# A four-stage transformer kernel on eight cores: new step orders on all engines, and the carry flags loaded behind the projection weights

**Trace summary.** The page is one execution under the profiler, slowest core; times in us unless marked ns, Lnnn a source line. Parts: engine busy times, 40 slices in busy tenths (PEclk is TensorE's granted clock), DMA queues, the critical chain, the costliest instruction groups (busy, mean ns, idle before and its releaser), DMA issues.

```text
span 273.0 us, 3624 instructions; the slowest of 8 cores (259.3 to 273.0 us)
## 1 busy us (share of the span) xinstructions
PE 249.9 (92%) x963; PEld 154.8 (57%) x963; DVE 200.2 (73%) x453; ACT 174.3 (64%) x383; POOL 155.8 (57%) x155
## 2 busy tenths in 40 slices
PE   7989989899999998998978997899999999999991
PEld 2446446556675445567454555455557755777760
DVE  5389889987896788777789787989585556444644
ACT  3565568438345569889998598798545514476532
POOL 5489473222042014995669998989502103979972
PEclk9999999999999999988885888888888888888886
DMA  5880000000000018000000000000000012250001
GB/s 101 212 255 12 2 1 0 2 1 0 0 0 4 0 26 233 4 0 0 0 0 1 4 0 0 0 0 4 0 0 0 0 28 86 81 184 2 1 0 38
DMA packets 6474, 8.76 MB, mean 32 GB/s; under 512 B 2163, under 2 KB 5043, under 8 KB 6454
## 3 DMA queue, kind: packets, MB, share of 16 engines
q1 hardware_dynamic: 6454, 8.53, 11.5%
HBM read 8.27 MB, written 0.26 MB: 31 GB/s over the span
## 4 chain that ended last, share of the span: by engine, by line
PE 78%; DVE 8%; ACT 6%; issue 4%; POOL 2%; DMA 1%; POOLq 0%; DVEq 0%; ACTq 0%
PE PS L1691 9%; PE PS L1833 8%; PE PS L1606 7%; PE PS L1610 7%; PE PS L1607 7%; PE PS L1542 5%; PE PS L1794 3%; PE PS L1531 3%; PE PS L1763 3%; PE PS L1790 3%; PE PS L1886 3%; PE PS L1668 3%; PE PS L1588 2%; PE PS L1778 2%; PE PS L1771 1%
## 5 line engine op out<-in xcount | busy, mean ns | idle before, releaser
L1474 DVE TENSOR_TENSOR_SCAN mh<-PS,entry,mdB 128x512 f32<-128x512 f32 x32 | 38.8, 1267 | 3.8 <-ACT PS L1056 2.6
L1606 PE MATMUL PS<-z,wsplit 128*128 128x512 f32 x80 | 40.3, 504 | 0.1
L751 POOL TENSOR_TENSOR mdB<-mdx,ys 128x1024 f32<-128x1024 f32 x16 | 37.4, 2362 | 4.1 <-DVE mdx L1424 2.6
L1387 DVE TENSOR_TENSOR hidden<-PS,silu 128x512 f32<-128x512 f32 x40 | 27.3, 686 | 15.8 <-PE PS L1610 5.7
L933 ACT ACTIVATE silu<-PS 128x512 f32<-128x512 f32 x40 | 23.2, 592 | 22.0 <-PE PS L1610 21.0
L1396 DVE TENSOR_TENSOR hidden<-PS,hidden 128x512 f32<-128x512 f32 x38 | 25.7, 687 | 13.5 <-PE PS L1668 13.4
L1610 PE MATMUL PS<-z,wsplit 128*128 128x512 f32 x80 | 33.3, 416 | 0.0
L1607 PE MATMUL PS<-z,wsplit 128*128 128x512 f32 x80 | 33.2, 416 | 0.0
L1691 PE MATMUL PS<-hidden,raw 128*128 128x512 f32 x52 | 27.2, 628 | 0.0
L1790 PE MATMUL PS<-mparts,pickr 128*128 128x512 f32 x37 | 21.4, 622 | 4.5 <-ACT CT L1089 1.8
L1833 PE MATMUL PS<-mP,ident 128*128 128x512 f32 x40 | 23.1, 712 | 1.4 <-DVE mP L1485 1.4
(11 more groups left out here) (215 smaller groups left out, 548.4 us busy)
## 6 DMA issues: line engine op xcount, KB each, us to landing
raw<-in_wm SPq DMA_DIRECT2D x10, 576.0 KB, 7.2
wtaps<-in_taps_wide SPq DMA_DIRECT2D x1, 512.0 KB, 3.9
X<-in_x SPq DMA_DIRECT2D x1, 256.0 KB, 6.2
out_x<-X SPq DMA_DIRECT2D x2, 128.0 KB, 1.9
X<-in_x SPq DMA_DIRECT2D x1, 192.0 KB, 3.2
wqkv<-in_wqkv SPq DMA_DIRECT2D x1, 192.0 KB, 2.8
raw<-in_wm SPq DMA_DIRECT2D x1, 192.0 KB, 4.2
wskip<-in_wskip SPq DMA_DIRECT2D x1, 128.0 KB, 5.9
```

What stands on the lines that cost most here:

```text
L751: pool.tensor_tensor(mdB[:, kk % 3], mdx[:, 1], mBs[n % 2].rearrange("p (o t) -> p o t", o=1).to_broadcast([P, 2, GW]), ALU.mult).then_inc ...
L1387: dve.tensor_tensor(buf["hidden"][:, kk % HIDDEN, :], bank(M_UP[kk % 2]), buf["silu"][:, kk % 2, :], ALU.mult)\
L1474: dve.tensor_tensor_scan(mh[:, n % 3, h, :], bank(S_DEC[h]), mdB[:, kk % 3, h, :], entry[:, h, n:n + 1], ALU.mult, ALU.add).then_inc(MAM[" ...
L1606: mm(dst, w[0], x[:, 0], start=start, stop=False)
```

**Starting point.**

| what | before |
|---|---|
| time, median of 2 runs | 275.07 us (274.94 to 275.20) |
| profiled execution: its time, span of its slowest core | 274.85 us, 273.0 us |
| spans of the 8 cores | 273.0, 272.6, 259.3, 261.1, 260.9, 262.6, 261.2, 259.3 us |
| mean granted TensorE clock | 0.881 and 0.880 on cores 0 and 1, 0.977 to 0.989 on the others |
| TensorE busy | 249.9 us (92%) |
| VectorE busy | 200.2 us (73%) |
| ScalarE busy | 174.3 us (64%) |
| GpSimd busy | 155.8 us (57%) |
| chain that ended last | TensorE 78%, VectorE 8%, ScalarE 6%, issue 4% |

**Computes.**

```python
# x: (4, 1024, 128)
# 1. causal linear attention, 16 heads of 8
q, k = elu(x @ Wq.T + bq) + 1, elu(x @ Wk.T + bk) + 1
v = x @ Wv.T + bv
kv = cumsum(k[..., :, None] * v[..., None, :], axis=tokens)
o = einsum('bhnd,bhnde->bhne', q, kv) @ Wo.T + bo
# 2. 16 experts of 64, top 2 of a softmax, and a shared expert
z = einsum('te,teh,ehd->td', cw, gated(einsum('td,edh->teh', x, W1)), W2)
# 3. selective state space: conv of 4 taps, silu, delta, B, C
h = exp(delta * A) * h + (delta * x) * B     # 16 states a channel, scanned over tokens
y = ((h . C) + x * W_D) * silu(skip) @ out_w.T
# 4. 8 experts of 341, top 2 of the logits
out = einsum('ne,enc->nc', route, silu(x @ w1) * (x @ w2) @ w3)
```

**Change tried.**

`carry` leaves the semaphore of `ident` and is issued behind `wqkv`, whose semaphore it now shares; ScalarE's first `features` step waits for that group. The lists of all four engines are laid out anew: the same steps, in another order. The core of the diff, with the head of each list:

```diff
 ORDER = {
     'act': [
-        ('normalize', 0), ('zT', 0), ('normalize', 1), ('features', 0), ('zT', 1), ('normalize', 2), ('qT', 0),
-        ('normalize', 3), ('zT', 2), ('features', 1), ('split', 0, 0), ('features', 2), ('split', 0, 1), ('qT', 1),
-        ('split', 0, 2), ('zT', 3), ('normalize', 4), ('normalize', 5), ('features', 3), ('split', 0, 3), ('oT', 0),
-        ('split', 0, 4), ('zT', 4), ('normalize', 6), ('qT', 2), ('qT', 3), ('zT', 5), ('features', 4),
-        ('split', 0, 5), ('oT', 1), ('oT', 2), ('features', 5), ('oT', 3), ('normalize', 7), ('zT', 6), ('result', 0),
-        ('qT', 4), ('features', 6), ('const', 0), ('zT', 7), ('qT', 5), ('split', 0, 6), ('qT', 6), ('oT', 4),
-        ('features', 7), ('split', 0, 7), ('moe_norm', 0), ('prep', 0, 0, 0), ('const', 1), ('qT', 7), ('oT', 5),
...
+        ('normalize', 0), ('zT', 0), ('features', 0), ('normalize', 1), ('normalize', 2), ('zT', 1), ('features', 1),
+        ('zT', 2), ('qT', 0), ('normalize', 3), ('features', 2), ('qT', 1), ('zT', 3), ('normalize', 4),
+        ('features', 3), ('split', 0, 0), ('oT', 0), ('qT', 2), ('zT', 4), ('split', 0, 1), ('split', 0, 2),
+        ('oT', 1), ('qT', 3), ('normalize', 5), ('features', 4), ('zT', 5), ('oT', 2), ('normalize', 6),
+        ('features', 5), ('qT', 4), ('oT', 3), ('split', 0, 3), ('normalize', 7), ('result', 0), ('zT', 6),
+        ('features', 6), ('zT', 7), ('const', 0), ('split', 0, 4), ('qT', 5), ('qT', 6), ('oT', 4), ('features', 7),
+        ('split', 0, 5), ('moe_norm', 0), ('oT', 5), ('prep', 0, 0, 0), ('qT', 7), ('const', 1), ('split', 0, 6),
...
     'dve': [
-        ('feature', 0), ('feature', 1), ('shift', 2), ('query', 0), ('feature', 2), ('mask', 0), ('output_row', 0),
-        ('query', 1), ('mask', 1), ('feature', 3), ('output_row', 1), ('query', 2), ('mask', 2), ('output_row', 2),
+        ('feature', 0), ('mask', 0), ('feature', 1), ('shift', 2), ('query', 0), ('feature', 2), ('output_row', 0),
...
+        ('feature', 0), ('mask', 0), ('feature', 1), ('shift', 2), ('query', 0), ('feature', 2), ('output_row', 0),
+        ('query', 1), ('mask', 1), ('feature', 3), ('output_row', 1), ('query', 2), ('output_row', 2), ('mask', 2),
         ('feature', 4), ('query', 3), ('output_row', 3), ('mask', 3), ('feature', 5), ('end', 0, 0, 0), ('mask', 4),
...
     'pe': [
         ('warm', 1, 7, 0), ('warm', 1, 7, 0), ('warm', 1, 7, 0), ('warm', 1, 7, 0), ('warm', 1, 7, 0),
-        ('warm', 1, 7, 0), ('warm', 1, 7, 0), ('warm', 1, 7, 0), ('warm', 1, 7, 0), ('zT', 0), ('warm', 1, 7, 0),
-        ('warm', 1, 7, 0), ('warm', 1, 7, 0), ('bias',), ('qkv', 0), ('warm', 1, 7, 0), ('warm', 1, 7, 0), ('zT', 1),
-        ('warm', 1, 7, 0), ('warm', 1, 7, 0), ('qT', 0), ('zT', 2), ('qkv', 1), ('qkv', 2), ('zT', 3), ('sums', 0),
-        ('qT', 1), ('state', 0), ('warm', 1, 7, 0), ('sums', 1), ('qkv', 3), ('state', 1), ('oT', 0), ('qT', 2),
-        ('zT', 4), ('warm', 1, 7, 0), ('sums', 2), ('state', 2), ('zT', 5), ('qkv', 4), ('oT', 1), ('qT', 3),
-        ('sums', 3), ('state', 3), ('y', 0), ('oT', 2), ('qkv', 5), ('zT', 6), ('y', 1), ('y', 2), ('oT', 3),
...
+        ('warm', 1, 7, 0), ('warm', 1, 7, 0), ('warm', 1, 7, 0), ('warm', 1, 7, 0), ('warm', 1, 7, 0), ('zT', 0),
+        ('bias',), ('qkv', 0), ('warm', 1, 7, 0), ('warm', 1, 7, 0), ('warm', 1, 7, 0), ('warm', 1, 7, 0), ('zT', 1),
+        ('state', 0), ('qkv', 1), ('warm', 1, 7, 0), ('qT', 0), ('zT', 2), ('sums', 0), ('qkv', 2), ('zT', 3),
+        ('state', 1), ('warm', 1, 7, 0), ('qT', 1), ('sums', 1), ('qkv', 3), ('zT', 4), ('warm', 1, 7, 0),
+        ('warm', 1, 7, 0), ('qT', 2), ('oT', 0), ('sums', 2), ('oT', 1), ('state', 2), ('qT', 3), ('qkv', 4),
+        ('sums', 3), ('zT', 5), ('y', 0), ('oT', 2), ('qT', 4), ('qkv', 5), ('state', 3), ('y', 1), ('oT', 3),
...
     'pool': [
-        ('kv', 0), ('kv', 1), ('shift', 2), ('kv', 2), ('split', 0, 0), ('kv', 3), ('split', 0, 1), ('split', 0, 2),
-        ('split', 0, 3), ('split', 0, 4), ('kv', 4), ('kv', 5), ('deviation', 0, 0, 0), ('deviation', 0, 0, 1),
-        ('kv', 6), ('kv', 7), ('split', 0, 5), ('prep', 0, 0, 0), ('split', 0, 6), ('deviation', 0, 1, 0),
...
+        ('kv', 0), ('kv', 1), ('shift', 2), ('kv', 2), ('kv', 3), ('split', 0, 0), ('kv', 4), ('split', 0, 1),
+        ('kv', 5), ('deviation', 0, 0, 0), ('deviation', 0, 0, 1), ('kv', 6), ('kv', 7), ('split', 0, 2),
+        ('prep', 0, 0, 0), ('split', 0, 3), ('split', 0, 4), ('split', 0, 5), ('split', 0, 6), ('split', 0, 7),
...
@@ -407,8 +407,8 @@
         LOADS = (range(0, 1), range(1, GT), range(GT, TILES))
         s_x = [sem(f"s_x{g}") for g in range(len(LOADS))]
         CONSTS = (
-            (("ident", ident), ("carry", carry)),
-            (("wqkv", wqkv),),
+            (("ident", ident),),
+            (("wqkv", wqkv), ("carry", carry)),
             (("tri", tri), ("heads", heads), ("wo", wo)),
             (("rev", rev), ("wg0", wg0), ("pickm", pickm)),
             (("nw", nw), ("wskip", wskip), ("win", win), ("cb", cb), ("taps", taps), ("wd2", wd2), ("bd2", bd2), ("wdd", wdd),
@@ -837,7 +837,7 @@
 
                 q = i % 2
                 if i == 0:
-                    const_wait(act, 0)
+                    const_wait(act, 1)
                 table(EXP_LN)
                 act.wait_ge(ATT["qkv_ready"], i + 1)
                 act.activation(amn[:, q, :], bank(qkv_bank(i), 2 * P), ACT.Relu, scale=-1.0).then_inc(ATT["negative_ready"], 1)
```

More of the change, by code:

```diff
@@ L108 @@
[L108 to L122, removed]
@@ L128 @@
[L128 to L132, removed]
@@ new lines @@
+        ('split', 0, 5), ('moe_norm', 0), ('oT', 5), ('prep', 0, 0, 0), ('qT', 7), ('const', 1), ('split', 0, 6),
+        ('prep', 0, 0, 1), ('silu', 0, 0, 0), ('oT', 6), ('oT', 7), ('silu', 0, 0, 1), ('split', 0, 7),
+        ('silu', 0, 0, 2), ('silu', 0, 0, 3), ('weights', 0, 0), ('result', 1), ('silu', 0, 0, 4), ('silu', 0, 0, 5),
+        ('split', 0, 8), ('moe_norm', 1), ('silu', 0, 0, 6), ('prep', 0, 1, 0), ('silu', 0, 0, 7), ('prep', 0, 1, 1),
+        ('silu', 0, 0, 8), ('sum', 0, 0), ('silu', 0, 1, 0), ('weights', 0, 1), ('silu', 0, 1, 1), ('silu', 0, 1, 2),
@@ new lines @@
+        ('B', 9), ('turned', 5, 1), ('split', 1, 5), ('decay', 8), ('B', 10), ('turned', 6, 0), ('turned', 6, 1),
+        ('C', 7), ('decay', 9), ('B', 11), ('B', 12), ('decay', 10), ('turned', 9, 0), ('decay', 11),
+        ('turned', 9, 1), ('C', 10), ('decay', 12), ('B', 13), ('turned', 11, 0), ('turned', 11, 1), ('split', 1, 6),
+        ('B', 14), ('decay', 13), ('B', 15), ('C', 13), ('decay', 14), ('residual',), ('decay', 15), ('skip',),
+        ('deviation', 2, 0, 0), ('center', 0), ('deviation', 2, 1, 0), ('center', 1), ('deviation', 2, 0, 1),
@@ new lines @@
+        ('deviation', 2, 1, 1), ('split', 1, 7), ('prep', 1, 0, 0), ('prep', 1, 1, 0), ('prep', 1, 1, 1),
+        ('silu', 1, 1, 0), ('silu', 1, 1, 1), ('silu', 1, 1, 2), ('silu', 1, 1, 3), ('weights', 1, 1),
+        ('silu', 1, 1, 4), ('split', 1, 8), ('silu', 1, 1, 5), ('silu', 1, 1, 6), ('silu', 1, 1, 7), ('split', 1, 9),
+        ('split', 1, 10), ('silu', 1, 1, 8), ('split', 1, 11), ('silu', 1, 1, 9), ('high', 1, 1, 8), ('split', 1, 12),
+        ('split', 1, 13), ('high', 1, 1, 9), ('silu', 1, 1, 10), ('silu', 1, 1, 11), ('split', 1, 14),
@@ new lines @@
+        ('silu', 1, 1, 12), ('high', 1, 1, 10), ('split', 1, 15), ('split', 1, 16), ('high', 1, 1, 11),
+        ('silu', 1, 1, 13), ('silu', 1, 1, 14), ('high', 1, 1, 12), ('high', 1, 1, 13), ('split', 1, 17),
+        ('split', 1, 18), ('silu', 1, 1, 15), ('high', 1, 1, 14), ('silu', 1, 1, 16), ('silu', 1, 1, 17),
+        ('split', 1, 19), ('high', 1, 1, 15), ('split', 1, 20), ('silu', 1, 1, 18), ('split', 1, 21),
+        ('silu', 1, 1, 19), ('high', 1, 1, 16), ('high', 1, 1, 17), ('silu', 1, 1, 20), ('high', 1, 1, 18),
@@ L145 @@
+        ('prep', 0, 0, 0), ('feature', 7), ('mask', 5), ('query', 6), ('mask', 6), ('output_row', 6), ('query', 7),
+        ('prep', 0, 0, 1), ('output_row', 7), ('route', 0, 0, 'total'), ('route', 0, 0, 'inverse'),
         ('route', 0, 0, 'score'), ('route', 0, 0, 'largest 0'), ('route', 0, 0, 'equal 0'),
-        ('route', 0, 0, 'ranked 0'), ('product', 0, 0, 0), ('route', 0, 0, 'highest 0'), ('route', 0, 0, 'first 0'),
-        ('route', 0, 0, 'others'), ('route', 0, 0, 'largest 1'), ('route', 0, 0, 'equal 1'),
+        ('route', 0, 0, 'ranked 0'), ('route', 0, 0, 'highest 0'), ('route', 0, 0, 'first 0'),
@@ L148 @@
+        ('route', 0, 0, 'others'), ('route', 0, 0, 'largest 1'), ('route', 0, 0, 'equal 1'), ('product', 0, 0, 0),
         ('route', 0, 0, 'ranked 1'), ('product', 0, 0, 1), ('route', 0, 0, 'highest 1'), ('route', 0, 0, 'first 1'),
@@ L152 @@
         ('product', 0, 0, 4), ('weigh', 0, 0, 2), ('prep', 0, 1, 0), ('product', 0, 0, 5), ('weigh', 0, 0, 3),
[L153 to L156, removed]
@@ L157 @@
```

(93 more changed lines are left out.)

108 lines of the change are left out of this document (42 added, 66 removed), and 4 rows, old and new, of the table ORDER.

**Predicted.** With every engine's work unchanged, only waits on the path could yield gain, through attention bound by VectorE and first experts by TensorE: 0.9 + 0.5 + 0.6 = 2.0 us, from 275.07 to 273.1 us, range 270.0 to 275.6.

**Effect.** The kernel now needs 3.7% less time.

| what | before | after |
|---|---|---|
| time, median | 275.20 us (10 runs, 274.94 to 276.29) | 266.13 us (11 runs, 264.49 to 276.46) |
| ratio | | 0.9633, 95% interval 0.9603 to 0.9663 |
| profiled execution: time, span of its slowest core | 274.85, 273.0 us | 265.88, 264.1 us |
| mean granted TensorE clock | 0.88 on cores 0 and 1, 0.98 on the others | 0.972 to 0.979 on all |
| TensorE, VectorE, ScalarE, GpSimd busy | 249.9, 200.2, 174.3, 155.8 us | 238.6, 200.2, 174.6, 155.0 us |

These numbers can't be read without one fact: the clock of a pair of neighbouring cores (0 and 1, 2 and 3, 4 and 5, 6 and 7) falls to 0.81 in the middle of some executions, which then end some 10 us later, and the ratio sets the changed kernel's executions without such a pair against those of the kernel before, whose ten times are all of the longer kind.

What follows compares the result with a forecast made beforehand.

Steps and rivals of the forecast that it cites:

- a launch without that: A launch in which cores 0 and 1 keep full clock ends near 264; faster by over 2% got 0.10.
- Tile 0's projection: Near the start: fewer warm-ups ahead, so the projection starts near 7.2 instead of 8.15; about 0.9 us won.
- ScalarE's wait of 1.20 us for the expert weights: At 14.05, ahead of features 2: the split now comes after features 3; counted 0.5 us, most being hidden.
- The reshuffles behind that: Reordering in attention, the first experts and later: counted as 0.6 us gain, which could as well be negative.
- stages that move as a block: Attention and first experts, with VectorE and TensorE nearly always busy, hand an earlier start on and offer little themselves.
- the sum of 2.0 us: Whole kernel: 0.9 for tile 0, 0.5 for ScalarE's wait and 0.6 for reshuffles, from 275.07 to about 273.1 us.
- VectorE, busy 16.38 of 19 us: Attention: VectorE is busy nearly the whole stretch, and an earlier start must pass through it.
- Taking carry off the identity's semaphore: Tile 0's transpose: its weight load starts at 5.93, the normalize ended only at 5.81; worth at most 0.1 us.

Runs made afterwards that it cites:

- the changed kernel with one piece put back: The changed kernel with the scan stage's 21 warm-ups placed as before, 20 ahead of the first spread and one behind: 264.46 us, ratio 1.0019.

**Why the prediction was wrong.**

**The main cause of the outcome.** The change moved the time from 275.20 to 266.13 us (ratio 0.9633) because the clock of pairs of neighbouring cores fell in fewer executions, not because the work itself got shorter. In the kernel before, the clock of cores 0 and 1 fell from full to 0.81 at about 116.7 us, and core 0 needed 12.0 us more from the first convolution to the end than core 4, which kept it. On one chip 48 of 68 pairs fell with the kernel before, 23 of 32 with only the head of the lists (attention) new, 5 of 28 with only what is behind the head new, and 6 of 32 with the changed kernel when its warm-ups ahead of the first projections (matmuls whose result nobody reads) were put back. In the changed kernel as measured it was 7 of 52. One fallen pair makes the execution slow, since the slowest core counts: before, all ten timed executions; after, six of the 13 with recorded clocks. On another chip, where the kernel before hardly lost a pair (3 of 116), it took 263.92 us itself, and the changed kernel with one piece put back took 264.46 us. The median has some luck in it: of the 11 timed executions of the changed kernel six kept all clocks, and with only five it would have been about 273 us.

**The clock was left out of the sum.** This is the step that failed. The prediction saw cores 0 and 1 at a mean clock of 0.88 and ending 10 us behind, and priced a launch without that at 264 us; the executions of the changed kernel without a fallen pair took 264.49 to 266.13 us. But it took the clock for something that a launch brings with it: it kept 275 us as the base, took 2.0 us off for waits and order, put the clock at nothing, and gave a gain of over 2% 1 in 10. It never asked what TensorE did ahead of 116.7 us. Taking the kernel before and moving only four matmuls of ones, from ahead of the first spread (a block of matmuls of the state-space stage) to between it and the first convolution, took the fallen pairs from 24 of 44 to 0 of 24 and the time from 275.27 to 264.00 us, in six executions against 11. So the placing of work whose result nobody reads can be enough for a gain of this size. That this placing is what helps in the changed kernel is not shown: the kernel before with the new order from the scan stage on contains it and still lost 11 of 28 pairs. Why a pair falls in one execution and not in the next stays open.

**Tile 0's projection, forecast 0.9 us earlier.** Right in kind: it started at 7.17 us on core 4 instead of 7.99. It was not handed on. On that core the first expert block began at 43.31 us against 43.23: attention gave it back. On cores 0, 3, 5 and 6 the bias and the projection ran at half the rate, 1.64 and 1.65 us instead of 0.91 each, and the sums of tile 0 began at 13.1 to 14.0 us instead of 12.7 to 12.9. The prediction counted the three warm-ups ahead of them as pure delay. With them in place a projection of 1.57 or 1.65 us was seen on 2 of 56 profiled cores, without them on 7 of 32.

**ScalarE's wait of 1.20 us for the expert weights, counted at 0.5 us.** The wait left, and ScalarE's features step of tile 2, which had stood behind it, then waited 1.70 us for a projection that the new list puts behind the sums of tile 0. The first feature product of tile 2 came 0.56 us earlier on core 4 (15.54 against 16.10), and none of it reached the end of attention's stage.

**The reshuffles behind that, counted at 0.6 us, in stages that move as a block.** There was no earlier start to hand on, so the block was not put to the test. On core 4 the way from the first expert block to the first convolution got 0.6 us shorter (68.05 us instead of 68.65), and half of that was lost behind it: the last residual add ended at 258.3 us against 258.6. Over all cores that kept their clock nothing is left: their spans were 261.4 us on average in the changed kernel and 261.0 us before. For the work the sum of 2.0 us was therefore 2.4 us too hopeful, and the 9 us came from the clock. The prediction also named VectorE, busy 16.38 of 19 us, as what attention waits for, while TensorE was busy 17.30 us in the same stretch. Taking carry off the identity's semaphore was priced at 0.1 us at most, and no run changes that alone.

**How far a fall reaches.** Neighbouring pairs of one die need not fall together: in one execution of the changed kernel with its first warm-ups put back, cores 4 and 5 had a mean clock of 0.882 while cores 6 and 7 of the same die kept 0.967 and 0.977. In five executions of several kernels, which took 285 to 289 us and left no trace, both pairs of a die were low. The Trainium skill, TensorE: Matmul & The Clock Gate, section "Seeing it yourself", tells of a peak-current limiter that takes a whole die to 13/16 of the clock once three of its cores run dense matmuls, and that depends on the data. The level agrees: 0.81 here. The reach does not agree in that execution, and the measurement decides. That current is what made the clock fall here, no run shows.

**What to carry to other kernels.**

When one neighbouring pair of cores ends late at a lower granted clock, find the microsecond at which it falls, read what TensorE did in the stretch ahead of it, and try a small move of matmuls there: here moving four was worth 11 us on one chip, more than all waits together. Compare two orders by the spans of cores that kept their clock, and count fallen pairs separately; a median of the slowest core mixes both, and on another chip the second may vanish. And a warm-up that seems to stand in the way may be what gives the next matmul its full rate more often; check the durations of the same matmul on all cores before counting it as idle time won.
